# An LSTM recurrence in 64 plain steps: order of the o product, place of the gate-input copies, and a product moved from GpSimd to VectorE

## What was changed

The o product of half 1 is made before its i and f products, so that TensorE no longer waits for ScalarE's sigmoid ahead of it, and the semaphore of half 1's o goes. ScalarE copies the gate inputs of step u + 1 inside step u, between tanh g and sigmoid o of each half, where it copied those of step u + 2 behind step u. VectorE also makes the weighed row times the backward weights, and GpSimd no longer does. `recur`'s waits for the copies of both halves, ahead of its first product, are as they were.

```diff
@@ output(j, n, q), GpSimd
-                G.tensor_tensor(t_s, run, diff, ALU.mult)
-                G.tensor_tensor(t_o, w, bw[0:SEGS, :], ALU.mult).then_inc(step_t, 1)
+                G.tensor_tensor(t_s, run, diff, ALU.mult).then_inc(step_t, 1)
                 pool.wait_ge(step_t, n + 1)
                 G.tensor_tensor(run, run, w, ALU.add).then_inc(run_s, 1)
-                G.tensor_tensor(t_s, t_s, t_o, ALU.subtract).then_inc(step_s, 1)
+                G.tensor_tensor(t_s, t_s, weighed_b[q], ALU.subtract).then_inc(step_s, 1)
...
@@ ScalarE
+            def seed_gates(u, q, x, w, extra=0):
+                act.wait_ge(a_o[x], u - 1)
+                act.wait_ge(h_r[x], u + extra)
+                nc.scalar.copy(gates_home(q, x)[:, SEGS:4 * SEGS].rearrange("p (c k) -> p c k", c=3),
+                               taken_in[q][:, 4 * x + 1:4 * x + 4, w:w + SEGS]).then_inc(seeded[x], 1)
+
+            def seed_cells(q, w):
+                nc.scalar.copy(cell_home(q)[:, 0:2 * SEGS].rearrange("p (x k) -> p x k", x=2),
+                               taken_in[q].rearrange("p (x c) k -> p x c k", x=2)[:, :, 0, w:w + SEGS]
+                               ).then_inc(seeded_g, 1)
+
+            def taken(pair, q):
+                act.wait_ge(xp_l[q], pair * 16 - (SEGL // 2 * 16 - 16))
...
-            def step(u, q, far=False):
-                for x in range(2):
-                    gates_apart(u, q, x, far)
-                    tanh_c(u, q, x)
+            def step(u, q, far, pair=None, w=2, extra=0):
+                i_f_and_g(u, q, 0, far)
+                if pair is not None:
+                    taken(pair, 1 - q)
+                    seed_gates(u + 1, 1 - q, 0, w, extra)
+                    seed_cells(1 - q, w)
+                gate_o(u, q, 0, far)
+                tanh_c(u, q, 0)
+                i_f_and_g(u, q, 1, far)
+                if pair is not None:
+                    seed_gates(u + 1, 1 - q, 1, w, extra)
+                gate_o(u, q, 1, far)
+                tanh_c(u, q, 1)
...
-                    step(it * 2 + q, q, far=True)
-                    seed_loaded(it * 2 + (q + 2), it + 1, q, 2)
+                    step(it * 2 + q, q, True, it + q)
...
@@ terms(n, j, q), VectorE, and the same in last_terms
                 dve.wait_ge(gate_r, n + 1)
+                V.scalar_tensor_tensor(weighed_b[q].rearrange("k (x f) -> k x f", x=2), h, gate[:, q:q + 1],
+                                       bw[0:SEGS, :].rearrange("k (x f) -> k x f", x=2), ALU.mult, ALU.mult)
                 V.tensor_scalar(weighed[q].rearrange("k (x f) -> k x f", x=2), h, gate[:, q:q + 1], None, ALU.mult
                                 ).then_inc(terms_r, 1)
...
@@ recur, TensorE
                 pe.wait_ge(a_if[0], u + 1)
-                apart(q, 1, 0, 3).then_inc(o_r[0], 1)
-                apart(q, 1, 1, 1)
-                apart(q, 1, 1, 2).then_inc(if_r[1], 1)
+                apart(q, 1, 0, 3).then_inc(o_r, 1)
+                for c in (3, 1, 2):
+                    ins = apart(q, 1, 1, c)
+                ins.then_inc(if_r[1], 1)
                 pe.wait_ge(a_g[0], u + 1)
                 apart(q, 1, 1, 0).then_inc(g_r[1], 1)
                 if back_of is not None:
                     turn_back(back_of, q)
-                pe.wait_ge(a_if[1], u + 1)
-                apart(q, 1, 1, 3).then_inc(o_r[1], 1)
```

More of the change, by code:

```diff
@@ L211, in build @@
         back = [at(flat_c, 7850 + 130 * x, P, P + 1) for x in range(2)]
-        run, diff, base, t_s, t_o, w_even, w_odd = (late[0:SEGS, i * D:(i + 1) * D] for i in range(7))
+        run, diff, base, t_s, w_even, w_odd, b_even, b_odd = (late[0:SEGS, i * D:(i + 1) * D] for i in range(8))
         total = base
         weighed = (w_even, w_odd)
+        weighed_b = (b_even, b_odd)
         own = big_a[0:SEGS, :, :]
@@ L299, in build @@
         if_r = [sem(f"gates_i_f_ready{x}") for x in range(2)]
-        o_r = [sem(f"gate_o_ready{x}") for x in range(2)]
+        o_r = sem("first_gate_o_ready")
         a_if = [sem(f"act_i_f_done{x}") for x in range(2)]
@@ L680, in seed_half, with i_f_and_g @@
                                home[q][:, 4 * x:4 * x + 4, w:w + SEGS]).then_inc(seeded[x], 1)
+            def seed_gates(u, q, x, w, extra=0):
[9 more added lines that the diff above has]
+                act.wait_ge(xp_l[q], pair * 16 - (SEGL // 2 * 16 - 16))
             def seed_loaded(u, pair, q, w, extra=0):
-                act.wait_ge(xp_l[q], pair * 16 - (SEGL // 2 * 16 - 16))
+                taken(pair, q)
+                seed_cells(q, w)
                 for x in range(2):
[L685 to L688, removed]
-                for x in range(2):
[L690 to L695, removed]
+                    seed_gates(u, q, x, w, extra)
+            def i_f_and_g(u, q, x, far):
                 i_f, o_g = homes(x, q, far)
                 act.wait_ge(if_r[x], u - (SEGL - 1))
-                nc.scalar.activation(i_f, g[:, SEGS:3 * SEGS].rearrange("p (c k) -> p c k", c=2),
+                nc.scalar.activation(i_f, gates_home(q, x)[:, SEGS:3 * SEGS].rearrange("p (c k) -> p c k", c=2),
                                      ACT.Sigmoid).then_inc(a_if[x], 1)
@@ L702, in gates_apart, with gate_o @@
                                      ).then_inc(a_g[x], 1)
-                act.wait_ge(o_r[x], u - (SEGL - 1))
-                nc.scalar.activation(o_g, g[:, 3 * SEGS:4 * SEGS], ACT.Sigmoid).then_inc(a_o[x], 1)
+            def gate_o(u, q, x, far):
+                i_f, o_g = homes(x, q, far)
+                if x == 0:
+                    act.wait_ge(o_r, u - (SEGL - 1))
+                nc.scalar.activation(o_g, gates_home(q, x)[:, 3 * SEGS:4 * SEGS], ACT.Sigmoid).then_inc(a_o[x], 1)
             def gates(u, q, x):
@@ L771, in _ @@
                 tanh_c(SEGL - 1, 1, x)
-            seed_loaded(SEGL + 1, SEGL // 2, 1, 1)
             with act.Fori(SEGL // 2, (WARM - 2) // 2) as it:
                 for q in range(2):
[L775 to L779, removed]
+                    step(it * 2 + q, q, False, it + q, 1)
+            step(WARM - 2, 0, False, WARM // 2 - 1, 1)
+            step(WARM - 1, 1, False, WARM // 2)
             with act.Fori(WARM // 2, STEPS // 2 - 1) as it:
                 for q in range(2):
-                    step(it * 2 + q, q, far=True)
-                    seed_loaded(it * 2 + (q + 2), it + 1, q, 2)
-            for q in range(2):
-                step(STEPS - 2 + q, q, far=True)
+                    step(it * 2 + q, q, True, it + q)
+            step(STEPS - 2, 0, True, STEPS // 2 - 1)
+            step(STEPS - 1, 1, True)
             act.wait_ge(flg, 1)
@@ L797, in _ @@
                     u0, m0 = sweep * SEGL + STEPS, sweep * (SEGL // 2) + STEPS // 2
-                    for q in range(2):
-                        seed_loaded(u0 + q, m0, q, 2, sweep)
+                    seed_loaded(u0, m0, 0, 2, sweep)
                     act.sem_inc(ago, 1)
@@ L803, in _ @@
                         for q in range(2):
[L804 to L807, removed]
+                            step(u + q, q, True, m + q, 2, sweep + 1)
+                    step(u0 + (SEGL - 2), 0, True, m0 + (SEGL // 2 - 1), 2, sweep + 1)
+                    step(u0 + (SEGL - 1), 1, True)
         @block.vector
```

## What the kernel has to compute

```python
x = x + gnn(layernorm(x), edge_index, edge_weight, W, b)       # 6250 nodes x 256, 100000 edges
h_in = layernorm(x)[None]                                       # one sequence of 6250 steps
def step(carry, xp):                                            # xp = x @ W_ih.T + b_ih + b_hh
    h, c = carry
    i, f, g, o = split(xp + h @ W_hh.T, 4)
    c = sigmoid(f) * c + sigmoid(i) * tanh(g)
    h = sigmoid(o) * tanh(c)
    return (h, c), h
lstm_out = scan(step, ...)
gate = argmax(lstm_out @ W_lin.T + b_lin)                       # 0 or 1 for every row
w = gate * lstm_out
inc = cumsum(w); prefix = inc - w; suffix = inc[-1] - inc
out = x + 2.0 * lstm_out + prefix * fw_att + suffix * bw_att
```

## Baseline

| | before |
|---|---|
| time, median of 3 | 1750.03 us (1748.64 to 1753.17) |
| the profiled execution | 1749.77 us, span 1747.9 us |
| 1450 to 1600 us: busy PE / PEld / DVE / ACT / POOL | 143.93 / 138.28 / 91.53 / 109.29 / 78.54 us |
| granted TensorE clock, 1450 to 1600 us | 1.00 |
| granted TensorE clock, 1600 to 1748 us | 0.89 |

### Profiler output for the unedited kernel

How to read it: one execution, slowest core, us unless ns; L and a number is a source line. 1 busy time by engine, 2 the same in 40 slices (tenths; PEclk the granted TensorE clock), 3 DMA queues, 4 the chain that set the end, 5 groups by cost and what they waited for, 6 DMA issues and landing times.

```text
span 1747.9 us, 35743 instructions
## 1 busy us (share of the span) xinstructions
PE 1457.9 (83%) x9419; PEld 1242.7 (71%) x9419; DVE 1365.2 (78%) x4075; ACT 554.3 (32%) x1902; POOL 1171.7 (67%) x1235
## 2 busy tenths in 40 slices
PE   6588768787877768898888988988989889999992
PEld 3358647676766535777777777777777778999992
DVE  8999899999999766777777777777777754666666
ACT  1131100000000002333333333333333357777771
POOL 0337867777777577777777777777777720488883
PEclk9799978889899877999999999999999999999996
DMA  8111233334333233444444444444444443333334
GB/s 223 28 48 27 58 95 88 83 89 138 87 87 90 72 97 118 142 140 139 140 141 139 138 129 139 141 140 138 140 139 140 132 136 119 120 119 119 119 107 148
DMA packets 71694, 202.43 MB, mean 116 GB/s; under 512 B 22785, under 2 KB 25046, under 8 KB 70773
## 3 DMA queue, kind: packets, MB, share of 16 engines
q0 software_dynamic: 48048, 116.84, 24.6%
q1 hardware_dynamic: 23600, 85.04, 14.7%
HBM read 160.49 MB, written 41.17 MB: 115 GB/s over the span
## 4 chain that ended last, share of the span: by engine, by line
PE 32%; POOL 27%; DVE 20%; issue 16%; DVEq 2%; ACT 1%; DMA 1%; POOLq 0%; SPq 0%; ACTq 0%
POOL big_a L547 26%; PE bank L1676 13%; PE bank L1601 6%; PE bank L1568 6%; DVE big_a L1027 5%; PE bank L1644 2%; DVE big_a L1023 2%; PE bank L1663 2%; DVE big_c L1025 1%; DVE listed L966 1%; DVE w_ih L966 1%; DVE big_b L1082 1%; PE bank L1670 1%; DVE big_c L1076 1%; DVEq L1085 1%
## 5 line engine op out<-in xcount | busy, mean ns | idle before, releaser
L547 POOL DMA_INDIRECT big_a<-support_scratch,stg_g x636 | 608.2, 956 | 200.4 <-issue 192.5
L1644 PE MATMUL bank<-big_a,big_c 128*125 128x256 f32 x1272 | 407.6, 412 | 89.7 <-issue 49.6
L1082 DVE TENSOR_TENSOR big_b<-big_b,bank 125x256 f32 x881 | 367.6, 417 | 83.8 <-PE bank L1644 66.4
L1076 DVE TENSOR_SCALAR big_c<-consts_sb,listed 128x125 f32<-128x125 f32 x881 | 320.5, 365 | 75.0 <-PE bank L1644 66.9
L1644 PEld LDWEIGHTS bank<-big_a,big_c 128*125 128x125 f32 x1272 | 199.9, 194 | 173.4 <-DVE big_c L1076 112.5
L520 POOL DMA_INDIRECT big_a<-support_scratch,stg_g x245 | 233.4, 953 | 89.8 <-issue 72.5
L1676 PE MATMUL bank<-big_c 128*128 128x125 f32 x2048 | 257.9, 282 | 11.1 <-issue 5.3
L1676 PEld LDWEIGHTS bank<-big_c 128*128 128x128 f32 x2048 | 240.9, 191 | 21.0 <-issue 11.3
L1601 PE MATMUL bank<-big_a,big_c 128*125 128x256 f32 x490 | 154.2, 455 | 83.4 <-DVE big_b L1082 71.7
L1663 PEld LDWEIGHTS bank<-xt,w_ih 128*128 128x128 f32 x1600 | 209.4, 192 | 11.8 <-ACT xt L601 1.2
L1670 PEld LDWEIGHTS bank<-big_c 128*128 128x128 f32 x1600 | 209.6, 192 | 10.7
(11 more groups left out here) (244 smaller groups left out, 1874.0 us busy)
## 6 DMA issues: line engine op xcount, KB each, us to landing
big_c<-gate_input_scratch SPq DMA_DIRECT2D x64, 508.0 KB, 3.3
gate_input_scratch<-pr SPq DMA_DIRECT2D x50, 508.0 KB
big_a<-support_scratch,stg_g POOLq DMA_INDIRECT x881, 2.7
support_scratch<-pr SPq DMA_DIRECT2D x12, 448.0 KB
big_b<-in_x SPq DMA_DIRECT2D x2, 1904.0 KB
out<-big_a SPq DMA_DIRECT2D x2, 1456.0 KB
big_b<-in_x SPq DMA_DIRECT2D x1, 1792.0 KB
out<-big_a SPq DMA_DIRECT2D x1, 1344.0 KB
```

The costliest lines, as they stand in the source:

```text
L547: pool.indirect_dma_start(out=ring[:, s, :], out_offset=None, in_=sup_d, in_offset=bass.IndirectOffsetOnAxis(ap=stg_g[:, q, n:n + 1], axis ...
L1076: V.tensor_scalar(oneh[:, s % HOTS, 0:SEGS], iota[:, 0:SEGS], src_of[:, ds(t, 1)], w_of[:, ds(t, 1)], ALU.is_equal, ALU.mult).then_inc(oh_ ...
L1082: V.tensor_tensor(at, at, bank[4 + s % PSR][0:SEGS, 0:D], ALU.add).then_inc(added, 1)
L1644: mm(bank[4 + s % PSR][0:SEGS, 0:D], oneh[:, s % HOTS, 0:SEGS], ring[:, s, :], start=True, stop=True).then_inc(prod, 1)
```

## Forecast, written ahead of the run

The second gate copy was to start each step: ScalarE's about 2.5 us plus TensorE's 2.17 make 4.67 us, 0.25 more than 4.42, in some 63 steps: 16 us. Forecast 1765 us, range 1751 to 1779.

## Timing with the edit

The edit cost 0.95% of the run time.

The changed kernel takes 1766.16 us (median of 8 runs, 1764.67 to 1769.32), the kernel before 1749.38 us (8 runs, 1748.54 to 1753.17). The ratio is 1.0095, 95% interval 1.0084 to 1.0106: 17 us slower.

The account below looks back on a forecast made before the run.

Parts of the forecast that it names:

- The main cause: Recurrence steps: TensorE still waits for both halves' gate copies before its first product, so the second copy starts the next step.
- the gap at TensorE's loop end: Recurrence loop: TensorE's loop-end gap was to hide in the new wait for the gate copies; no size given.
- ScalarE's part: Each step, from half 0's sigmoid through both halves' work to the second gate copy: about 2.5 us.
- TensorE's part: Each step, product pairs up to half 0's next sigmoid: 2.39 us today, 2.17 us after one pair leaves.
- the pair that left: One of nine product pairs before half 0's next sigmoid, put at about 0.22 us, leaves this path.
- The removed wait: Each step, TensorE's wait for half 1's sigmoid of i and f before the last o product goes.
- its other side: Copies fit ScalarE's idle time; TensorE gains 0.1 to 0.2 us a step: 1740 us; chance of faster 0.13.
- VectorE's operation: VectorE's extra product, estimated at about 0.4 us, fits its idle time before half 0's sigmoid and bounds no step.
- The 0.3 us forecast for the very end: At the kernel's very end, the shorter GpSimd chain gives back perhaps 0.3 us.
- the upper end of its range: Longer idle time on TensorE could cost clock, putting the time above the forecast; range up to 1779 us.

## Looking back

### Why the prediction was right

The forecast was 1765 us in a range of 1751 to 1779; the measured median is 1766.16 us.

**The main cause was named and is shown.** The kernel got slower because TensorE's wait for both halves' copies of the next step's gate inputs still stands ahead of its first product, while the copies, moved into the step before, are now done only just in time: the second one starts each step. The prediction said so. With that wait for half 1 alone put behind four products, and all else as changed, the kernel took 1739.6 us instead of 1766.16. The wait thus costs 26.6 us, on average 0.415 us in each of 64 steps; in the steps with output the step went from 4.685 to 4.27 us. The copies alone, put into the kernel before, cost 14.3 us (1763.66 us), which is most of the net loss of 17 us. As forecast, the gap at TensorE's loop end hides in the new wait: products start at 1561.77, 1566.46 and 1571.14, the same distance with and without a loop end, where the kernel before took 4.25 and 4.59 us.

**The sum was right in its total; its two parts were off in opposite ways.** ScalarE's part, from half 0's sigmoid to TensorE's start, was put at about 2.5 us and measured 2.63 (1563.83 to 1566.46). To the end of the second gate copy (1566.35) it was 2.52, as the terms add up; what was missing is the 0.11 us from there to TensorE's start. Among the terms two errors cancelled: behind the first gate copy the next start came after 0.40 us, not 0.46, and half 1's sigmoid started 0.31 us behind tanh c, not 0.21. That sigmoid waits for TensorE: half 1's i and f products stand one place later in the new order. The turn-back behind them starts at 1565.46 and the g product pair between takes 0.22 us, so their last record (0.275 us) ends at about 1565.40, and the sigmoid starts at 1565.43. With the copies moved but the old order it was 0.19 us behind tanh c (1563.42 to 1563.61). So the path is not ScalarE's alone, as the prediction had it.

TensorE's part was put at 2.17 us: nine product pairs took 2.39 us in the kernel before, and 0.22 us was taken off for the one that leaves. It measured 2.05. The eight pairs had taken the same before (1562.55 to half 0's sigmoid at 1564.61, 2.06 us); the mis-sized term is the pair that left, which took 0.33 us there and not 0.22. The sum is 4.68 us against a forecast of 4.67, so part of the closeness is luck.

**The removed wait: right in size, for another reason.** The prediction priced its other side, the case that the copies do not bind, at 1740 us, with 0.1 to 0.2 us gained in each step because TensorE no longer waits for half 1's sigmoid ahead of the last o product. The product order alone, on the kernel before, gives 1741.96 us (7.4 us faster), and the changed kernel with the late copy wait 1739.6 us. But the gain is not where it was expected. In the steps with output that wait held nothing up: the o product started 0.23 us behind the second turn-back product (1566.24, 1566.47), as the product in that place does without the wait (0.22 us: 1562.94, 1563.16). With the order alone the half of a loop turn without the loop end took 4.28 us instead of 4.25, and the half with it 4.28 instead of 4.59. What the new order removes there is TensorE's gap at the loop end. That this gain showed at its forecast size is luck.

Beside the moved copies the rest of the change brings no gain: with the copies alone the kernel took 1763.66 us, 2.5 us less than with the whole change. Half 1's sigmoid starts 1.49 us behind half 0's there (1562.12 to 1563.61) instead of 1.60 us, its i and f products standing one place earlier. That the order accounts for the whole 2.5 us was not tried by itself.

**VectorE and GpSimd bound nothing.** The move of the product by the backward weights alone gave 1747.77 us (ratio 0.9991, interval 0.9982 to 1.0001). VectorE's operation takes 0.39 us between starts, as estimated, and 0.43 and 0.10 us of idle time remain behind it in the two halves of a loop turn. The 0.3 us forecast for the very end is below what the times can tell, but the profiles show it: from VectorE's weighed products of the last row but one to its first product of the last row is 3.15 us before (1713.95 to 1717.10) and 2.86 us with the move alone (1713.47 to 1716.33).

**The clock did not move.** The granted clock was 1.00, the 2.4 GHz level, between 1450 and 1700 us in both kernels, although TensorE's busy time fell from 48.91 to 45.67 us in the 50 us from 1550. The prediction had held the upper end of its range open for a fall; none came.

The Trainium skill (Perfetto Trace Analysis, section "Optimization Strategy") advises to take the gaps of the most-contended engine and find which semaphore ends each. The trace agrees with it here: 28.4 us of gaps in the product groups, all ended by the gate copy.

### What to carry to other kernels

When work is moved within an engine's in-order stream, look up who waits for it and where that wait stands: a copy that was done a step ahead cost TensorE nothing here, and the same copy done just in time set the pace, though it fits its engine's idle time. Put such a wait directly ahead of the first instruction that needs it; here that turned 17 us lost into 10 us won. A change of three parts is to be timed part by part, since the gain of one (7.4 us) can hide under the loss of another. And a gain of the expected size is not yet the expected gain: here it sat at the loop end, not in the wait that was removed.

### What the runs showed of the hardware that was not expected

TensorE's gap at the end of a loop turn was there only where the loop body ends with a product behind a wait for another engine. This is the kernel before, TensorE's timeline, first of the steps without turn-back and then of those with it:

```profile
1456.46 0.49 PE L1676 MATMUL bank<-big_c 128*128 128x125 f32 x2 [0.30 <-ACT big_c L698]
1457.13 3.65 PE L1676 MATMUL bank<-big_c 128*128 128x125 f32 x30 [0.18 <-issue]
1461.08 3.94 PE L1676 MATMUL bank<-big_c 128*128 128x125 f32 x32 [0.30 <-ACT big_c L698]
...
1561.65 0.38 PE L1708 MATMUL bank<-big_c 128*125 128x129 f32 x2
...
1561.88 0.49 PE L1676 MATMUL bank<-big_c 128*128 128x125 f32 x2
...
1562.55 3.63 PE L1676 MATMUL bank<-big_c 128*128 128x125 f32 x30 [0.18 <-issue]
...
1566.24 0.38 PE L1708 MATMUL bank<-big_c 128*125 128x129 f32 x2
```

From the start of the last product of the loop body to that of the next step's first 0.67 us pass, both where that product had waited 0.30 us (1456.46 to 1457.13) and where it had hardly waited (1561.88 to 1562.55). In the other half the same two instructions take 0.33 us: the group of 32 that begins at 1566.47 lasts 3.96 us, the group of 30 behind them 3.63. So the loop end costs 0.34 us here, which is also the difference of the two halves (4.59 and 4.25 us).

In the two kernels whose loop body ends without such a product (the order alone, and the changed kernel with the late copy wait) both halves take the same: about 4.27 us with turn-back and 4.31 us without. In the steps without turn-back TensorE then waits for h of half 0 in every step, and a gap at the loop end could hide in that; with turn-back there is no such wait. First the kernel with the late copy wait, then the order alone:

```profile
1459.85 4.04 PE L1694 MATMUL bank<-big_c 128*128 128x125 f32 x32 [0.27 <-DVE big_c L1248]
```

```profile
1460.23 4.09 PE L1677 MATMUL bank<-big_c 128*128 128x125 f32 x32 [0.23 <-DVE big_c L1235]
```

These kernels differ from the one before in the order of the products as well as in the wait, so no run isolates what in the loop body's end makes the gap. The Trainium skill (Advanced Engine Details and Errata, section "Control Flow Timing") gives about 108 ns for a compare-and-branch; the extra distance here is larger, 0.67 - 0.33 = 0.34 us, and which further parts it has stays open.
